# Copying the edge attributes to the attribute pass's units from DRAM to DRAM, in the stage that scatters pairs

**Trace summary.** How to read it: one execution, slowest core, us unless ns; L and a number is a source line. 1 busy time by engine, 2 the same in 40 slices (tenths; PEclk the granted TensorE clock), 3 DMA queues, 4 the chain that set the end, 5 groups by cost and what they waited for, 6 DMA issues and landing times.

```text
span 10943.6 us, 218815 instructions
## 1 busy us (share of the span) xinstructions
PE 8122.6 (74%) x56538; PEld 7173.3 (66%) x56539; DVE 6792.1 (62%) x15646; ACT 3737.6 (34%) x7526; POOL 4967.9 (45%) x4705
## 2 busy tenths in 40 slices
PE   4799960787988879854789887876977975677673
PEld 3576640776877769743689876865956864666663
DVE  5577750466565665664246479588587696666665
ACT  0122210503405225033310443644634533444442
POOL 0777776163170550720035046055073172777772
PEclk7555555898998999977999999999999998788885
DMA  8776669785976749614987599798997994666664
GB/s 335 199 211 214 211 157 18 277 219 156 311 202 219 247 134 335 197 55 131 347 274 227 203 336 331 253 330 265 324 328 243 344 332 144 162 161 165 160 157 61
DMA packets 2130198, 2454.37 MB, mean 224 GB/s; under 512 B 666460, under 2 KB 1475262, under 8 KB 2129666
## 3 DMA queue, kind: packets, MB, share of 16 engines
q1 hardware_dynamic: 1609900, 1277.30, 38.8%
q0 software_dynamic: 301504, 974.53, 30.4%
q10 hardware_dynamic: 218645, 200.87, 6.5%
HBM read 1531.33 MB, written 920.68 MB: 224 GB/s over the span
## 4 chain that ended last, share of the span: by engine, by line
PE 34%; DMA 19%; POOL 14%; issue 11%; SPq 10%; DVE 7%; ACT 2%; ACTq 1%; DVEq 1%; POOLq 0%
PE ps L804 18%; SPq L610 9%; PE ps L820 8%; POOL big L716 6%; DMA rec<-big,idx_ring 6%; DMA gath<-msg_units,unit_at_d 4%; POOL gath L706 3%; DMA att_units<-big 3%; DMA big<-rec 3%; POOL pair_s L690 2%; DMA big<-kv_table,src_at 2%; PE ps L824 2%; POOL rec L678 2%; ACT big L1196 1%; PE ps L912 1%
## 5 line engine op out<-in xcount | busy, mean ns | idle before, releaser
L706 POOL DMA_INDIRECT gath<-msg_units,unit_at_d x2176 | 2324.2, 1068 | 3524.2 <-DMA msg_units<-gath 2700.8
L820 PE MATMUL ps<-onehot,gath 128*128 128x125 f32 x17408 | 2491.3, 288 | 747.3 <-ACT gath L1063 479.7
L820 PEld LDWEIGHTS ps<-onehot,gath 128*128 128x128 f32 x17408 | 2131.7, 193 | 1107.0 <-issue 483.7
L804 PE MATMUL ps<-big,onehot 125*128 x19584 | 2331.1, 280 | 611.0 <-DVE onehot L1414 464.3
L804 PEld LDWEIGHTS ps<-big,onehot 125*128 125x128 f32 x19584 | 2264.2, 195 | 680.7 <-issue 677.8
L1414 DVE TENSOR_SCALAR onehot<-row_b,part 125x512 f32<-125x512 uint8 x2448 | 1188.4, 486 | 1350.2 <-PE ps L804 1272.9
L1050 ACT ACTIVATE gath<-ps 128x512 f32<-128x512 f32 x2176 | 1300.1, 597 | 1184.0 <-PE ps L804 1181.0
L1432 DVE TENSOR_TENSOR onehot<-iota,node_d 128x500 f32<-128x500 f32 x2176 | 1468.4, 675 | 199.9 <-PE ps L820 144.8
L716 POOL DMA_INDIRECT big<-kv_table,src_at x1088 | 1088.9, 1001 | 564.0 <-issue 295.2
L678 POOL DMA_INDIRECT rec<-big,idx_ring x832 | 972.0, 1168 | 279.6 <-issue 235.0
L1063 ACT ACTIVATE gath<-gath 128x512 f32<-128x512 f32 x1088 | 685.4, 630 | 1074.2 <-DVE gath L1439 1064.2
(11 more groups left out here) (209 smaller groups left out, 9470.3 us busy)
## 6 DMA issues: line engine op xcount, KB each, us to landing
msg_units<-gath SPq DMA_DIRECT2D x2176, 256.0 KB, 4.8
big<-rec SPq DMA_DIRECT2D x1360, 256.0 KB
row_b<-node_row_s ACTq DMA_DIRECT2D x544, 256.0 KB, 5.1
att_units<-big SPq DMA_DIRECT2D x273, 388.0 KB, 5.6
big<-in_attr_t SPq DMA_DIRECT2D x208, 256.0 KB
rec<-big SPq DMA_DIRECT2D x1, 42640.0 KB, 152.4
big<-rec SPq DMA_DIRECT2D x272, 132.0 KB, 5.5
gath<-msg_units,unit_at_d POOLq DMA_INDIRECT x2176
```

The costliest lines, as they stand in the source:

```text
L706: pool.indirect_dma_start(ring[:, q, :, :].rearrange("p k f -> p (k f)"), None, units, bass.IndirectOffsetOnAxis(ap=unit_at[w][:, g:g + 1] ...
L804: ins = pe.matmul(ps[:, r, c], onehot[0:NT, r, c], big[0:NT, ds(at_[q] + NA * NODES_PAD, D)], start=True, stop=True)
L820: ins = pe.matmul(ps[:, RING + r, 0:NT], ring[:, q, j, 0:D], hots[:, r, j, :], start=j == 0, stop=j == UNIT - 1)
```

**Old kernel.**

| what | value |
|---|---|
| median of three runs | 10,959.55 us |
| profiled execution, its time | 10,945.18 us |
| profiled execution, its span | 10,943.6 us |
| busy: PE, DVE, POOL, ACT | 74%, 62%, 45%, 34% |
| read from and written to HBM | 1,531.33 MB, 920.68 MB |
| packets on SyncE's queue (q1) | 1,609,900, 38.8% of the 16 DMA engines' span |

**Reference program.**

```python
# node features x: (6250, 128); edge_attr_64: (106250, 64)
def _L1_gnn_ref(x, edge_index, temporal_features, W_S_w, W_S_b, W_T_w, W_T_b, T_w, T_b):
    row, col = (edge_index[0], edge_index[1])
    self_features = x @ W_S_w.T + W_S_b
    neighbor_features = x[col] @ W_T_w.T + W_T_b
    temporal_encodings = temporal_features @ T_w.T + T_b
    messages = neighbor_features + temporal_encodings
    aggregated = jax.ops.segment_sum(messages, row, num_segments=num_nodes)
    return jax.nn.relu(self_features + aggregated)
```

**Change tried.** The 66 floats are no longer loaded to the ring and stored with the sums. In the stage `metadata`, SyncE issues 16 DMAs, after its load of `x_t`, that copy them from `rec` to `att_units` in DRAM. A unit in `att_units` is now 4 x 128 floats of sums followed by 4 x 66 floats of attributes. The first phase of the attribute pass stores 512 floats per unit. The gather takes all 776 floats of a unit, as before, and GpSimd waits for the copies ahead of its gathers in the attribute pass.

```diff
-LEAD = 4
+COPIES = 16
...
-        att_r = part_of_big([P, Q, UNIT, D + AX], RE * NODES_PAD)
+        att_r = part_of_big([P, Q, ATT_W], RE * NODES_PAD)
+        a64_r = att_r[:, :, MSG_W:].rearrange("p r (k f) -> p r k f", f=AX)
...
         def unit_ring(way):
-            return att_r if way == "attr" else gath[:, :, :].rearrange("p r (k f) -> p r k f", f=D)
+            return (att_r[:, :, 0:MSG_W] if way == "attr" else gath[:, :, :]).rearrange("p r (k f) -> p r k f", f=D)
...
                 sp.dma_start(T(XT), A["x_t"]).then_inc(src_in, 16)
+
+                for k in range(COPIES):
+                    u = slice(k * UNITS // COPIES, (k + 1) * UNITS // COPIES)
+                    sp.dma_start(att_units[u, MSG_W:].rearrange("u (j w) -> u j w", j=UNIT),
+                                 rec[u.start * UNIT:u.stop * UNIT, AT_A64:AT_A64 + AX]
+                                 .rearrange("(u j) w -> u j w", j=UNIT)).then_inc(a64_kept, 16)
                 with nc.allow_non_contiguous_dma(reason="one word of each unit"):
                     sp.wait_ge(pair_made, PIECES)
                     sp.dma_start(node_row["d"].ap().rearrange("(g p) -> p g", p=P),
...
-                def load_a64(i, q):
-                    sp.dma_start(ring[:, q, :, D:D + AX],
-                                 rec[ds((i * Q + q) * GSLOTS, GSLOTS), AT_A64:AT_A64 + AX]
-                                 .rearrange("(p j) w -> p j w", j=UNIT)).then_inc(a64_in[q], 16)
-
-                if way == "attr":
-                    for q in range(LEAD):
-                        load_a64(0, q)
...
                             g = i * (2 * Q) + h * Q + q
-                            ahead, lap_a = (q + LEAD) % Q, i * 2 + h + (q + LEAD) // Q
-                            if way == "attr" and not (last and h == 1 and q + LEAD >= Q):
-                                if not (first and h == 0 and q + LEAD < Q):
-                                    sp.wait_ge(stored[ahead], 16 * (laps_before + lap_a))
-                                load_a64(lap_a, ahead)
                             sp.wait_ge(evicted, base + g + 1)
-                            if way == "attr":
-                                sp.wait_ge(a64_in[q], 16 * (i * 2 + h + 1))
-                            sp.dma_start(units[ds(g * P, P), :].rearrange("p (j w) -> p j w", j=UNIT), ring[:, q, :, :])\
-                              .then_inc(stored[q], 16)
+                            sp.dma_start(units[ds(g * P, P), 0:MSG_W].rearrange("p (j w) -> p j w", j=UNIT),
+                                         ring[:, q, :, :]).then_inc(stored[q], 16)
...
-                ring, units = unit_ring(way), unit_table(way)
+                ring, units = att_r if way == "attr" else gath, unit_table(way)
                 if w == "s":
                     pool.wait_ge(src_in, 16 * 3)
+                if way == "attr":
+                    pool.wait_ge(a64_kept, 16 * COPIES)
...
                         if way == "attr":
                             for j in range(UNIT):
-                                ins = pe.matmul(ps[0:AX, RING + r, P:P + NT], ring[:, q, j, D:D + AX], hots[:, r, j, :],
+                                ins = pe.matmul(ps[0:AX, RING + r, P:P + NT], a64_r[:, q, j, :], hots[:, r, j, :],
                                                 start=j == 0, stop=j == UNIT - 1)
```

More of the change, by code:

```diff
@@ L401, in program @@
         pair_in, words_made = sem("pair_in"), sem("words_made")
-        stored, gathered, ea_in, a64_in = (sems(k, Q) for k in ("stored", "gathered", "ea_in", "a64_in"))
+        stored, gathered, ea_in = (sems(k, Q) for k in ("stored", "gathered", "ea_in"))
+        a64_kept = sem("a64_kept")
         row_in = sems("row_in", 2 * Q // RING)
@@ L706, in edges @@
                     pool.indirect_dma_start(
-                        ring[:, q, :, :].rearrange("p k f -> p (k f)"), None, units,
+                        ring[:, q, :], None, units,
                         bass.IndirectOffsetOnAxis(ap=unit_at[w][:, g:g + 1], axis=0)).then_inc(gathered[q], 16)
```

**Effect.** Slower: a run takes 2.8% more time than it did.

The changed kernel takes 11,261.62 us (median of 8 runs, 11,237.29 to 11,274.33), the kernel before 10,955.34 us in the same number of runs: a ratio of 1.0282, 95% interval 1.0271 to 1.0293. That is 306 us slower (2.8%).

A forecast was written before the change was run, and what follows sets the result against it. Transfers were taken to bound the attribute pass's first phase, and SyncE's queue the end of `metadata`. 233 us of delay against 200 us saved, 33 us lost, gave 10,990 us, range 10,890 to 11,160 us.

The forecast's parts named there:

- the sum: Whole kernel: 233 us of delay in the stage `metadata` against 200 us saved in the attribute pass, 33 us lost.
- The gain in the attribute pass: Attribute pass, first phase: set by transfers, not TensorE; smaller stores take it from 466 us to about 265, 200 us saved.
- The gather phase of the attribute pass unchanged: Attribute pass, second phase: it gathers the same 3104 bytes per unit, so its time stays.
- What queues behind the copies: Stage `metadata`, SyncE's queue: `node_row_d`'s store (114.6 us) and `pair_s`'s load wait behind the copies; delay C - 52 us, C their time.
- The time of the copies: Stage `metadata`: 139,264 pieces of 264 bytes, DRAM to DRAM, take 285 us, an estimate between 209 and 458 us.
- The bound of 458 us: Stage `metadata`: upper bound on the copies' time, at the 3.3 ns a piece of the `node_row_d` store.
- The way to the other side: Stage `metadata`: copies at the metadata loads' pace, 209 us; delay 157 us, kernel near 10,915 us; chance of faster 0.31.
- my formula: Stage `metadata`: new end at 1796 + C + 115 against 1963 us, a delay of C - 52 us; C is the copies' time.

**Why the prediction was wrong.**

I had forecast 10,990 us, 0.3% slower, with a range up to 11,160 us; measured were 11,262 us against 10,955 us. The direction was right, but by the sum the change cost 33 us, and it cost 306: a factor of nine.

**The gain in the attribute pass: right.** I said that its first phase, bound by its transfers, would take 265 us in place of 466, since it no longer loads and stores the attributes. It took 251 us, with TensorE busy for 98% of it; the stores alone span 249 us in place of 459, so 210 us were won against 200 forecast.

**The gather phase of the attribute pass unchanged: right.** It took 472 us against 470.

**What queues behind the copies: right.** I said that the store of `node_row_d` and the load of `pair_s` stand behind the copies in SyncE's queue, so that the stage is late by the copies' time less 52 us. With copies of 600 us this gives 548 us; the stage was late by 531 us, mainly since the store of `node_row_d` took 100 us and not 115. The load of `pair_s` behind it, which the stage waits for, landed together with it.

**The time of the copies: the step that failed.** I took 285 us, as an estimate between the 209 us of as many 16-byte loads and the 458 us that the pace of the 4-byte stores of `node_row_d` makes. They took 600 us, above even the bound. I had costed the copies by the number and the bytes of their pieces alone. What these runs show in its place is that the pace goes mainly by whether a piece begins and ends on a multiple of 32 bytes where it is written. The bound of 458 us was too low for these copies: its row has one partly written block of 32 bytes a piece, the copies have one or two.

The main cause of the measured outcome: 139,264 writes of 264 bytes that begin or end inside a block of 32 bytes, on the queue that the rest of the stage needs. They made the copies 600 us long and the stage 531 us late, against 210 us won. The number that shows it: with the pieces 288 bytes long, so that each begins and ends on a multiple of 32 bytes, as many copies in the same place took 289 us in place of 600, and the kernel 10,906 us in place of 11,262, one run against a median. That is slightly faster than the 10,958 us of the kernel before. My 285 us would have been right for those pieces, by luck and not by reason. The place on the queue is the other part of the cause: with the same slow copies issued behind the first sum pass's stores, the kernel took 11,015 us, and the stage that scatters pairs was not late at all. They cost 255 us there, in the stages behind.

That it is mostly the write, and not reading DRAM, is shown by the same pieces written from SBUF, which took 485 us. That a partial end makes most of it is shown by 264-byte pieces laid 288 bytes apart, all starting on the boundary: 519 us. The number of pieces, my first suspect after the result, is a small part: pieces of 1,056 bytes, a quarter as many and all on the boundary, still took 233 us, 56 us less than the 289 us.

**The way to the other side.** As the strongest way to a faster kernel I had named copies at the pace of the metadata loads, 209 us, and a kernel near 10,915 us. No run had copies of 209 us. The 288-byte pieces came out faster than the kernel before even with 289 us, since less follows the copies than I had put down: 82 us pass from the issue of `node_row_d` to that of `node_row_s` in place of 115 and more, and the copies began 18 us earlier. The stage was 183 us late there, and not the 237 us of my formula.

The Trainium skill's page "DMA: Bandwidth & Descriptors", section "How a descriptor splits into AXI transactions", has a beat of 32 bytes and says that a descriptor which doesn't start on a multiple of 256 bytes fetches the bytes from the boundary below, which costs beats. By my estimate from that rule the slow and the fast pieces need the same beats: a piece of 264 bytes takes up nine beats from its start, as one of 288 bytes does, and with the same starts they took 3.7 ns against 2.1. So beats do not explain the amount. The Trainium skill's page "DMA: Bandwidth & Descriptors", section "Specifications", states that below 512 bytes the DMA engines do read-modify-write and miss line rate; here size did count, as pieces of 288 bytes were copied at 218 GB/s and pieces of 1,056 bytes at 321. But pieces of 264 bytes, hardly smaller than 288, were copied at 67 GB/s, so in these runs size below 512 bytes was not the main thing that made the writes slow.

What stays open is the smallest block that counts. A multiple of 32 bytes is enough in these runs, a multiple of 8 is not, and 16 was not tried. Nor was it separated whether two pieces that share a block cost more than two partial blocks, or how much of the cost of a partial end lies in the read of the same piece. The 288-byte pieces, the pieces from SBUF and the 264-byte pieces on aligned starts are one run each; their differences of 81 us and more in the copies' time are read from one trace each.

**What to carry to other kernels.**

Before many small pieces are written to DRAM, look at where each begins and ends: padding 264 bytes to 288 more than halved the copies' time here, though it moved more bytes. A copy that "has room" has room only if its queue has nothing behind it that the stage's end needs, and only as far as the DMA engines have time left: issued below a gather phase, the same copies cost 255 us there. And a range for a transfer whose like is not in the trace should reach beyond the slowest similar row, not stop at it.

**What the runs showed that was not expected.**

- With 264-byte pieces the DMA share in the profile was 1.37 at 67 GB/s, with 288-byte pieces 1.39 at 218 GB/s. Here the busy share told nothing of how well the engines were used; the GB/s beside it did.
- While GpSimd scattered pairs, all copies were slower: 94 GB/s in place of 218 with 288-byte pieces, 43 in place of 67 with 264-byte pieces. GpSimd's own pace hardly changed: it issued its last scatter at 1971.8 us, against 1959.3 us before.
- The store of `node_row_d`, 34,816 pieces of 4 bytes, took 114.6 us before, 3.3 ns each. It has one partly written block a piece, as the 264-byte pieces on aligned starts had, which took 3.7 ns.
